# Source rows scaled on ScalarE, one near product of 256 columns per tile, and 126 head groups

### What does this kernel compute?

```python
# layer 0
h   = x @ w
agg = segment_sum(edge_weight[:, None] * h[src], dst, N)
x   = layernorm(x + relu(agg + b))
# layer 1
agg = segment_sum(edge_attr, dst, N)
h   = relu(concat([x, agg], 1) @ W1.T + b1)
x   = layernorm(x + h @ W2.T + b2)
```

### What does the change do?

The head takes 126 groups, so 265 are sparse, and the chunks are cut evenly (24 of them); tiles are 21.6 nodes wide at the end where they were 22.5. Attributes and rows share one ring of five. From slot 26 on, ScalarE scales the gathered rows in place, and one product of 256 columns takes attributes and rows with the plain one-hot; the scaling stands at the end of the slot before, behind its tile copies. The loads of x are counted on five semaphores in place of one, and the weighted one-hot of the first slots lies in the buffer of x1.

```diff
-HEAD = 124
+HEAD = 126
-ROWS_RING = 5
-ATTR_RING = 4
+RING = 5
+SCALED = 26
-OVERHANG = 9
-TILE_NODES = 22.5
+OVERHANG = 8
+TILE_NODES = 21.6
...
+    chunk_first = min((chunks_of(REACH - 0.25 * k) for k in range(64)),
+                      key=lambda firsts: (len(firsts), -min(b - a for a, b in zip(firsts, firsts[1:]))))
...
+        edges = sbuf("edges", [P, RING, 2, SLOTS, D])
+        attr_sb, rows = (edges[:, :, k, :, :] for k in range(2))
...
             def weigh(i):
-                act.wait_ge(onehot_ready, i + 1)
-                for s in range(SLOTS):
-                    ins = S.activation(weighted[:, i % 2, s, :], onehot[:, i % 2, s, :], ACT.Copy,
-                                       scale=weight_s[:, i, s:s + 1])
+                if i < SCALED:
+                    act.wait_ge(onehot_ready, i + 1)
...
+                    return
+                tiles = [c for c in range(SLOTS) if lines(i, c)]
+                act.wait_ge(gathered[i % RING], 64 * (i // RING) + 16 * len(tiles))
+                for c in tiles:
+                    ins = S.activation(rows[:, i % RING, c, :], rows[:, i % RING, c, :], ACT.Copy,
+                                       scale=weight_s[:, i, c:c + 1])
                 ins.then_inc(weighted_ready, 1)
...
             for i in range(SLOTS_ALL):
-                if i + 1 < NS:
+                if i + 1 < SCALED:
                     weigh(i + 1)
...
                 if i - 6 in unit_at:
                     deviate(1, unit(unit_at[i - 6]))
+                if SCALED <= i + 1 < NS:
+                    weigh(i + 1)
...
+                if i >= SCALED:
+                    pe.wait_ge(weighted_ready, i + 1)
                 for s in range(SLOTS):
-                    T.matmul(near_ps[NEAR * s:NEAR * (s + 1), 0:D], onehot[:, b, s, :], attr_sb[:, i % ATTR_RING, s, :],
-                             start=True, stop=True)
+                    n = 1 if i < SCALED else 2
+                    ins = T.matmul(near_ps[NEAR * s:NEAR * (s + 1), 0:n * D], onehot[:, b, s, :],
+                                   edges[:, i % RING, 0:n, s, :], start=True, stop=True)
```

More of the change, by code:

```diff
@@ L50 @@
 X_EARLY = 5
+X_SEMS = 5
 X_SLOTS = (9, 20)
@@ L129, in home, with chunks_of @@
         return at if at < BOUND else BOUND + (at - BOUND) % RS
[L132 to L140, removed]
+    def chunks_of(reach):
+        firsts = [0]
+        for t in range(1, TILES + 1):
+            lo, hi = firsts[-1] / SLOTS, t / SLOTS
+            nodes = middle(hi) - middle(lo)
+            count = (hi - lo) * GROUP
+            slack = 4.0 * sqrt(count) * (2 * N / E) * (hi * GROUP / E) + 1.5
+            if nodes + slack > reach:
+                firsts.append(t - 1)
+        return [*firsts, TILES]
+    chunk_first = min((chunks_of(REACH - 0.25 * k) for k in range(64)),
+                      key=lambda firsts: (len(firsts), -min(b - a for a, b in zip(firsts, firsts[1:]))))
     CHUNKS = len(chunk_first) - 1
@@ L382, in build @@
         parts_t = sbuf("parts_t", [P, PARTS, HEAD, SLOTS])
-        attr_sb = sbuf("attr_sb", [P, ATTR_RING, SLOTS, D])
-        rows = sbuf("rows", [P, ROWS_RING, SLOTS, D])
+        edges = sbuf("edges", [P, RING, 2, SLOTS, D])
+        attr_sb, rows = (edges[:, :, k, :, :] for k in range(2))
         head_attr = sbuf("head_attr", [P, HEAD_ATTR_RING, SLOTS, D])
         onehot = sbuf("onehot", [P, 2, SLOTS, NEAR])
-        weighted = sbuf("weighted", [P, 2, SLOTS, NEAR])
         attr_onehot = sbuf("attr_onehot", [P, 2, SLOTS, NEAR])
@@ L408, in build @@
         hT = sbuf("hT", [P, HALVES, SPAN])
+        weighted = x1[:, 0:2, :].rearrange("p b (s n) -> p b s n", s=SLOTS)
         stats = sbuf("stats", [P, 2, UNIT, 6])
@@ L499, in build @@
         tail_zeroed = sem("tail_zeroed")
-        x_loaded = sem("x_loaded")
+        x_loaded = [sem(f"x_loaded{i}") for i in range(X_SEMS)]
         area_zeroed = sem("area_zeroed")
@@ L525, in build @@
         wide_known = sem("wide_known")
-        attr_loaded = [sem(f"attr_loaded{i}") for i in range(ATTR_RING)]
+        attr_loaded = [sem(f"attr_loaded{i}") for i in range(RING)]
         head_attr_loaded = [sem(f"head_attr_loaded{i}") for i in range(HEAD_ATTR_RING)]
-        gathered = [sem(f"gathered{i}") for i in range(ROWS_RING)]
+        gathered = [sem(f"gathered{i}") for i in range(RING)]
         onehot_ready = sem("onehot_ready")
@@ L574, in build, with wait_for_x @@
         FIRST_COLS = slice(HEAD_COLS, HEAD_COLS + EARLY * SLOTS)
[L575 to L580, removed]
+        def wait_for_x(engine, k):
+            engine.wait_ge(x_loaded[k % X_SEMS], 16 * (k // X_SEMS + 1) + (16 if k == X_PARTS - 1 else 0))
         STORES = [16 * sum(1 for u in order if set_of[u] == k) for k in range(3)]
@@ L606, in attr_count_of @@
         def attr_count_of(i):
-            return 16 * sum(attr_loads(j) for j in range(i % ATTR_RING, i + 1, ATTR_RING))
+            return 16 * sum(attr_loads(j) for j in range(i % RING, i + 1, RING))
         buffers = (s1, x1, s1[:, :, :].rearrange("p c d -> p (c d)"), hT,
@@ L621, in build @@
                         [near_ps, group_ps, chunk_ps, near_ps, group_ps])
-        assert ATTR_RING == 4 and TILE_BANKS == 4
+        assert RING >= 4 and TILE_BANKS == 4
         def unit(u):
@@ L688, in load_attr @@
             def load_attr(i):
-                to, semaphore = attr_sb[:, i % ATTR_RING, :, :], attr_loaded[i % ATTR_RING]
+                to, semaphore = attr_sb[:, i % RING, :, :], attr_loaded[i % RING]
                 if i < EARLY:
@@ L705, in load_head_attr @@
                              ).then_inc(head_attr_loaded[a % HEAD_ATTR_RING], 16)
-            for i in range(ATTR_RING):
+            for i in range(RING):
                 load_attr(i)
@@ L725, in load_x @@
                 sp.dma_start(x_res[:, lo:hi, :], x[lo * P:hi * P, :].rearrange("(h p) d -> p h d", p=P)
-                             ).then_inc(x_loaded, 16)
+                             ).then_inc(x_loaded[k % X_SEMS], 16)
                 if k == X_PARTS - 1:
-                    sp.dma_start(x_res[0:LAST_ROWS, BLOCKS - 1, :], x[(BLOCKS - 1) * P:N, :]).then_inc(x_loaded, 16)
+                    sp.dma_start(x_res[0:LAST_ROWS, BLOCKS - 1, :], x[(BLOCKS - 1) * P:N, :]).then_inc(x_loaded[k % X_SEMS], 16)
             def store(u):
@@ L745, in _ @@
                         load_head_attr(a + HEAD_ATTR_RING)
-                    j = i + ATTR_RING
+                    j = i + RING
                     if j < NS:
@@ L794, in gather @@
             def gather(i):
-                wait(pool, near_ready, i - ROWS_RING + 1)
+                wait(pool, near_ready, i - RING + 1)
                 if HEAD + i == FULL:
@@ L800, in gather @@
                     if lines(i, c):
-                        pool.indirect_dma_start(rows[:, i % ROWS_RING, c, :], None, x,
+                        pool.indirect_dma_start(rows[:, i % RING, c, :], None, x,
                                                 bass.IndirectOffsetOnAxis(ap=src_s[:, i, c:c + 1], axis=0)
-                                                ).then_inc(gathered[i % ROWS_RING], 16)
+                                                ).then_inc(gathered[i % RING], 16)
             pool.wait_ge(first_src_loaded, 16)
@@ L1094, in zero_tail @@
                 at = lines(i, 2)
-                for ring, buffer in ((ATTR_RING, attr_sb), (ROWS_RING, rows)):
-                    V.memset(buffer[:, i % ring, 2:4, :], 0.0).then_inc(tail_zeroed, 1)
+                for buffer in (attr_sb, rows):
+                    V.memset(buffer[:, i % RING, 2:4, :], 0.0).then_inc(tail_zeroed, 1)
             def make_keys(k):
@@ L1282, in _ @@
                     keep_wide()
-                if i == NS - 1 - max(ROWS_RING, ATTR_RING) + 1:
-                    dve.wait_ge(near_ready, NS - min(ROWS_RING, ATTR_RING))
+                if i == NS - RING:
+                    dve.wait_ge(near_ready, NS - RING)
                     zero_tail()
@@ L1289, in _ @@
                     if unit_at[i - 1] == order[0]:
-                        dve.wait_ge(x_loaded, 16 * X_LOADS)
+                        for k in range(X_PARTS - X_SEMS, X_PARTS):
+                            wait_for_x(dve, k)
                     residual_0(unit(unit_at[i - 1]))
@@ L1365, in weigh @@
             def weigh(i):
-                act.wait_ge(onehot_ready, i + 1)
-                for s in range(SLOTS):
-                    ins = S.activation(weighted[:, i % 2, s, :], onehot[:, i % 2, s, :], ACT.Copy,
-                                       scale=weight_s[:, i, s:s + 1])
+                if i < SCALED:
+                    act.wait_ge(onehot_ready, i + 1)
+                    for c in range(SLOTS):
+                        ins = S.activation(weighted[:, i % 2, c, :], onehot[:, i % 2, c, :], ACT.Copy,
+                                           scale=weight_s[:, i, c:c + 1])
+                    ins.then_inc(weighted_ready, 1)
+                    return
```

(25 more changed lines are left out.)

### Where does the old version spend its time?

One profiled execution on the slowest core, in us unless ns is written; L12 is line 12 of the kernel. 1 busy time (PEld: TensorE's weight loads), 2 busy tenths in 40 slices (PEclk: granted clock), 3 DMA queues, 4 the chain that ended last, 5 costly groups with the idle time before them and its releaser, 6 DMA issues.

```text
span 1404.8 us, 42093 instructions
## 1 busy us (share of the span) xinstructions
PE 1255.4 (89%) x14312; PEld 868.7 (62%) x14312; DVE 997.0 (71%) x3458; ACT 771.8 (55%) x2349; POOL 1050.0 (75%) x1073
## 2 busy tenths in 40 slices
PE   3478799998988999999999998999999999999775
PEld 1355567665656656665666675675666677677544
DVE  5887678887865896668868675767768766775344
ACT  7935455646563565645645564565655656664332
POOL 7777777777777777777777777777777777777771
PEclk9557999999999999999999999999999999999988
DMA  6466766555555555555533433443443334344441
GB/s 203 118 189 183 208 173 170 163 159 145 163 160 153 151 164 158 163 161 157 155 110 109 109 110 105 110 113 112 109 114 105 110 108 115 106 110 118 117 113 35
DMA packets 217717, 190.86 MB, mean 136 GB/s; under 512 B 25346, under 2 KB 183024, under 8 KB 217504
## 3 DMA queue, kind: packets, MB, share of 16 engines
q1 hardware_dynamic: 181908, 116.05, 27.9%
q0 software_dynamic: 34144, 70.00, 19.4%
q10 hardware_dynamic: 1452, 2.10, 0.5%
HBM read 181.64 MB, written 6.40 MB: 134 GB/s over the span
## 4 chain that ended last, share of the span: by engine, by line
PE 40%; POOL 28%; issue 12%; DVE 9%; DMA 5%; ACT 5%; DVEq 1%; ACTq 1%
POOL rows L801 28%; PE chunk_ps L1654 11%; PE tile_ps L1639 10%; DMA rows<-in_x_dram,src_s 3%; PE near_ps L1614 3%; PE dense_ps L1678 2%; PE group_ps L1594 2%; PE near_ps L1626 2%; PE group_ps L1604 2%; PE dense_ps L1695 2%; DMA head_attr<-in_attr_dram 2%; PE dense_ps L1705 2%; DVE keys L1107 1%; DVE stats L1168 1%; DVE lanes L1103 1%
## 5 line engine op out<-in xcount | busy, mean ns | idle before, releaser
L801 POOL DMA_INDIRECT rows<-in_x_dram,src_s x1067 | 1048.8, 983 | 326.2 <-issue 318.3
L1639 PE MATMUL tile_ps<-keys,lanes 128*128 128x392 bf16 (+3 forms) x2148 | 406.1, 318 | 22.2 <-DVE keys L1107 12.2
L1394 ACT ACTIVATE big<-tile_ps 128x294 f32 (+3 forms) x716 | 311.9, 464 | 188.5 <-PE tile_ps L1639 172.5
L1369 ACT ACTIVATE weighted<-onehot,weight_s 128x32 f32<-128x32 f32 x1068 | 255.1, 310 | 199.3 <-DVE onehot L875 189.6
L1654 PE MATMUL chunk_ps<-big 128*64 128x128 f32 x4508 | 334.1, 284 | 0.0
L1103 DVE SCALAR_TENSOR_TENSOR lanes<-ramp,lane_t,parts_t 128x384 bf16<-128x384 f16 x496 | 301.6, 608 | 0.0
L1654 PEld LDWEIGHTS chunk_ps<-big 128*64 128x64 f32 x4508 | 243.1, 138 | 92.2 <-issue 91.6
L1639 PEld LDWEIGHTS tile_ps<-keys,lanes 128*128 128x128 bf16 x2148 | 193.3, 103 | 143.4 <-issue 44.1
L1128 DVE TENSOR_TENSOR area<-area,group_ps 128x128 f32 (+11 forms) x267 | 86.7, 325 | 239.0 <-PE group_ps L1604 231.0
L1378 ACT ACTIVATE staged<-near_ps 128x256 f32<-128x256 f32 (+1 forms) x267 | 114.2, 428 | 192.7 <-PE near_ps L1626 186.1
L1118 DVE TENSOR_TENSOR big<-big,tile_ps 128x98 f32 x473 | 155.1, 328 | 84.5 <-ACT big L1394 75.9
(11 more groups left out here) (206 smaller groups left out, 1026.5 us busy)
## 6 DMA issues: line engine op xcount, KB each, us to landing
attr_sb<-in_attr_dram SPq DMA_DIRECT2D x1032, 64.0 KB
head_attr<-in_attr_dram SPq DMA_DIRECT2D x124, 256.0 KB
rows<-in_x_dram,src_s POOLq DMA_INDIRECT x1067
big<-in_x_dram SPq DMA_DIRECT2D x13, 448.0 KB
out_dram<-hT SPq DMA_DIRECT2D x30, 192.0 KB
attr_sb<-in_attr_dram SPq DMA_DIRECT2D x8, 256.0 KB
plane_i<-in_dst_dram ACTq DMA_DIRECT2D x1, 780.0 KB, 7.0
plane_i<-in_src_dram SPq DMA_DIRECT2D x1, 780.0 KB, 7.2
```

Source lines behind the costliest of these rows:

```text
L801: pool.indirect_dma_start(rows[:, i % ROWS_RING, c, :], None, x, bass.IndirectOffsetOnAxis(ap=src_s[:, i, c:c + 1], axis=0)).then_inc(gath ...
L1369: ins = S.activation(weighted[:, i % 2, s, :], onehot[:, i % 2, s, :], ACT.Copy, scale=weight_s[:, i, s:s + 1])
L1394: S.activation(A[:, half_of[c], :, bass.ds(at + (node + skip), n - skip)], product[:, :, skip:n], ACT.Copy).then_inc(tile_copied, 1)
L1639: ins = T.matmul(tile_ps[v % TILE_BANKS][:, 0:n * BLOCKS], lanes[:, k % TILE_RING, r, :], keys[:, k % TILE_RING, node * BLOCKS:(node + n) ...
```

### How long did it take before?

| | |
|---|---|
| time, median of 3 (range) | 1404.79 us (1403.88 to 1410.61) |
| profiled execution, its span | 1406.57 us, 1404.8 us |
| TensorE (PE) busy | 1255.4 us, 89% |
| TensorE busy between 1050 and 1250 us | 193.06 of 200 us |
| GpSimd (POOL) busy | 1050.0 us, 75% |
| VectorE (DVE) busy | 997.0 us, 71% |
| ScalarE (ACT) busy | 771.8 us, 55% |
| gathers, L801 | 1067, mean 983 ns |
| chunk products, L1654 | 4508 matmuls, 334.1 us |
| tile products, L1639 | 2148 matmuls, 406.1 us |
| near products, L1614 and L1626 | 2136 matmuls each, 118.4 and 114.5 us |
| chain that ended last | PE 40%, POOL 28%, issue 12%, DVE 9% |

### What was predicted before the run?

GpSimd's gathers were taken to bound the kernel: 1404.8 us, less 10.3 for eight gathers, plus 1.2 for scaling in the tail, about 1395.7 us. Predicted 1395.5 us, 8 times in 10 between 1388 and 1407 us.

### Faster or slower?

Slower: a run takes 1.9% more time than it did.

| | before | after |
|---|---|---|
| time, median | 1405.89 us (4 runs) | 1433.01 us (4 runs, 1431.9 to 1433.77) |
| ratio, 95% interval | | 1.0192 (1.0176 to 1.0209) |
| span of the profiled execution | 1404.8 us | 1431.4 us |
| ScalarE busy | 771.8 us | 843.9 us |
| TensorE busy | 1255.4 us | 1256.1 us |

The account below looks back on a forecast made before the run.

Parts of the forecast that it names:

- The other terms are off the path.: Beside GpSimd's gathers and the tail: changes to TensorE's products and tiles and ScalarE's scalings were said not to set the time.
- nothing holds the gathers up: GpSimd's gathers: longest wait for TensorE's near product 0.3 us, no longer than the issue gap itself.
- Eight gathers fewer, 10.3 us on the path: GpSimd's gather stream: two more head groups remove 8 gathers of 1.288 us each, saving 10.3 us, all on the path.
- The scaling's share of the tail, 1 to 1.5 us: Behind the last gather, in a tail of 28 us: scaling the last group's rows adds 1 to 1.5 us.
- Half as many products at twice the width, 0.1 to 0.3 us per slot: TensorE's near products, 0.64 us in 16 matmuls per slot: may save 0.1 to 0.3 us, 24 to 70 us over 239 slots.
- Four scalings of 128 columns in about 1.3 us: ScalarE, 55% busy: a slot's four scalings go from 0.96 us over 32 columns to about 1.3 us over 128.
- TensorE's other terms: TensorE, off the path: one more chunk product and eight more tiles cost time, narrower tiles give some back.
- One chunk product more: TensorE: 196 more matmuls of 74 ns, costing 14.5 us, off the path.
- Eight more tiles: TensorE: cost about as much as the added chunk product's 14.5 us, off the path.
- narrower tiles: TensorE's tile products: give some 20 us back, off the path.
- The way named for a slower end: Rows wait for ScalarE's scaling, TensorE lags 0.1 us per slot, ring fills: 24 us, 1420 us; slower by over 0.5%: 0.15.

### Why was the prediction wrong?

The forecast was 1395.5 us, faster by 0.7%; the kernel took 1433.01 us.

- **The step that failed: "The other terms are off the path."** The forecast added up gathers, products and scalings; the loads of edge attributes it did not name, so it put any change in them at nothing, without a reason, and took over from the kernel before that nothing holds the gathers up. The main cause of the outcome is the address at which the attributes' ring of buffers starts. Two more head groups lengthen some tables that lie ahead of that ring in SBUF and shorten others, which moves it by 96 bytes, from 128 to 224 past a multiple of 256. A 512-byte packet of attributes then takes 31.6 ns instead of 27.4 ns; while the head's attributes are loaded too, SyncE falls behind with its loads (a head load's issue goes from 0.33 to 1.45 us in the median), TensorE waits for head attributes, the ring fills, and the gathers, which nothing had held up before, wait. With 32 bytes of padding ahead of the ring and nothing else the changed kernel took 1399.18 us, 34 us less; the kernel before, moved to the very address by 96 bytes of padding and otherwise untouched, took 1424.13 us instead of 1405.31. Over half of the delay arises early, while x too is loaded through SyncE's queue: the last load of x is issued at 170.89 us with the padding and at 188.80 us without it. That the address is the cause is shown; why it makes packets dearer, and how that backs up SyncE's queue, is not.
- **Eight gathers fewer, 10.3 us on the path: right, where the loads don't interfere.** With the padding and without the scaling, so with the new head, chunks, tiles and ring alone, the kernel took 1395.43 us against 1406.28 us for the kernel before on the same chip, 10.9 us less. That this is the very time forecast is chance, as the forecast had the scaling in it.
- **The scaling's share of the tail, 1 to 1.5 us: neither confirmed nor refuted.** From the start of the last gather to the end it was 30.4 to 32.2 us in the three kernels that scale the rows, and 28.3 to 31.1 us in the five that don't, so kernels of one kind differ by more than the share that was forecast.
- **Half as many products at twice the width, 0.1 to 0.3 us per slot: far too much.** Between 850 and 1250 us the near products kept TensorE busy for 51.92 us in 78.5 slots before, 0.66 us per slot, and for 48.56 us in 76 slots after, 0.64 us. In one slot of the kernel before, 16 matmuls of 128 columns took from 1001.09 to 1001.73 us, 0.64 us; after, 8 of 256 columns take the same. Near products and scaling in a slot of the changed kernel, timeline near 1000 us:

```profile
1003.37 1.25 ACT L1384 ACTIVATE edges<-edges,weight_s 128x128 f32<-128x128 f32 x4
...
1005.51 0.64 PE L1634 MATMUL near_ps<-edges,onehot 128*32 128x256 f32 x8
```

- **Four scalings of 128 columns in about 1.3 us: right,** 1.25 us above.
- **TensorE's other terms: off the path as said, but partly mis-sized.** One chunk product more was put at 14.5 us and added 9.3 us of busy time (334.1 to 343.4 us). Eight more tiles were put at about as much; by the kernel before, 406.1 us for 496 tiles, eight cost 6.5 us. Together with 20 us back for narrower tiles that made -5.5 us; the tile products fell by 5.8 us, to 400.3 us.
- **The way named for a slower end,** rows that wait for ScalarE until the ring fills, at 24 us: the ring did fill, but loads filled it. With the 32 bytes of padding, the waits of the gathers for the wide near product (total us, times, longest us) are small, and what the scaling and the wide product cost by themselves is 3.7 us (1399.18 against 1395.43 us, both padded):

```profile
POOL edges L808 <- PE near_ps L1635: 6.5, 13, 1.3
```

### What carries over to other kernels?

A change of a table's size moves every buffer behind it. When a load becomes dearer although its bytes are the same, compare the partition addresses of its destination in the two programs, and test with a few bytes of padding, in the old kernel too. The duration of a load's issue shows whether the engine that issues it keeps up: 0.33 us here where SyncE rested between slots, 1.45 us in the median where it did not. That sign alone would not have warned of this change, as in the kernel before SyncE rested for 163 of the 400 us between 250 and 650 us. A forecast that calls loads off the path should therefore also ask whether the change moves their buffers.

### What did the runs show of the hardware?

- DMA packets of 512 bytes, nearly all into SBUF, between 300 and 650 us, by the destination's start past a multiple of 256 bytes as counted from the program: 27.2 ns at 0 (two kernels), 27.4 ns at 128, 28.5 ns at 160 (both kernels), 31.4 to 31.7 ns at 224 (three kernels). All four starts are multiples of 32. Packets of 2048 and 4096 bytes, whose buffers moved by the same bytes, were not dearer at 224.
- The Trainium skill, page "DMA: Bandwidth & Descriptors", section "How a descriptor splits into AXI transactions", says that the first transaction of a descriptor that does not start at a multiple of 256 bytes starts at the boundary below, and that the unused bytes still cost beats (of 32 bytes). Its words are of reads; taken over to the destination here, as an estimate from that page, a packet of 512 bytes would cost 16 beats from 0, 20 from 128, 21 from 160 and 23 from 224. The measured prices stand in that order, but not in that proportion: 128 costs 27.4 ns where 0 costs 27.2 ns, and nearly the whole rise lies between 160 and 224. The measurement decides; why 224 is dear, no run here shows.
- In the later stage, between 750 and 1250 us, where no head attributes are loaded, the same packets took 29.4 to 29.7 ns at 224 and 27.2 to 27.4 ns at the other starts, a rise of 8%. It had no effect on the time there: all of the changed kernel's delay of TensorE, 31 us, was there by 745.8 us. In the head's stage a rise of 4 to 5% (28.5 ns) had no effect on the time in either kernel and one of 15% did, so the price at which the time begins to suffer lies between 28.5 and 31.4 ns there.
